# Reordering the drain of a fused transformer layer and folding its fallback programs into the main block

### What is the reference?

```python
x = x + sparsemax_cross_attention(layernorm(x), ctx)   # 16 heads of 16; sparsemax over 257 keys
x = x + causal_self_attention(layernorm(x))            # 16 heads, softmax over 32 keys
h = layernorm(x)
probs = softmax(h @ router_w.T + router_b)             # 8 experts
best = argmax(probs)                                   # one expert for each token
x = x + (h @ expert_w[best].T + expert_b[best]) * max(probs)
```

### Which lines change?

The drain's calls stand in another order on TensorE, ScalarE and VectorE, with the lists of bank uses to match. The two general programs no longer have blocks of their own: each is a set of functions, one for each engine, that the main block calls at the end of that engine's queue inside one `If` on the flag. On SyncE the `If` stands before the wait for the last stores. One wait before the transpose for the flag is gone. The main block and the second general program share semaphores, which SyncE clears inside the `If`, so only where the programs are needed.

```diff
 ACT_ORDER, tail and end:
-    (("probs", 4), ("turn_first", 3), ("qk", 3), ("attend", 4), ("values", 3), ("last", 2), ("gates", 5), ("scores", 3), ("turn_second", 4)),
-    (("probs", END - 1), ("turn_first", END), ("qk", END), ("values", END), ("scores", END), ("gates", END - 2), ("turn_second", END - 1),
+    (("last", 2), ("probs", 4), ("turn_first", 3), ("qk", 3), ("attend", 4), ("values", 3), ("gates", 5), ("scores", 3), ("turn_second", 4)),
+    (("probs", END - 1), ("turn_first", END), ("qk", END), ("gates", END - 2), ("scores", END), ("turn_second", END - 1), ("values", END),
 DVE_ORDER, tail:
-    ... (("y", 3), ("route", 5), ("proj", 4), ("bias", 5), ("scores", 3)),
+    ... (("y", 3), ("route", 5), ("proj", 4), ("scores", 3), ("bias", 5)),
...
 sync:
         for g in (END - 2, END - 1, END):
             store(g)
+        sp.wait_ge(flag_made, 2)
+        with needed(sp):
...
+            cross[0](sp)
+            rest[0](sp)
         sp.wait_ge(stored[0], NG // 2 * 16)
         sp.wait_ge(stored[1], NG // 2 * 16)
...
@@ tensor @@
             step(k)
         for k in TAIL:
             old, first, second, third = k - 2, k - 3, k - 4, k - 5
+            experts(third, 0)
+            turn_last(old)
             project(first)
-            route(third)
-            experts(third, 0)
             turn(old, 1, 0)
             turn(old, 1, 1)
+            route(third)
             turn_probs(second)
             output(old, 0)
+            experts(third, 1)
             turn_first(first)
             turn(old, 2, 0)
             turn(old, 2, 1)
             project_queries(first)
             output(old, 1)
-            experts(third, 1)
-            attend(second)
             turn(old, 3, 0)
             turn(old, 3, 1)
             output(old, 2)
+            attend(second)
+            experts(third, 2)
             project_values(first)
-            experts(third, 2)
-            turn_last(old)
             output(old, 3)
             project_out(second)
             turn_gates(third)
             if there(old + 1):
                 turn(old + 1, 0, 0)
                 turn(old + 1, 0, 1)
+            self_scores(first)
+            experts(third, 3)
+            turn_second(second)
             gate_biases(third)
-            experts(third, 3)
-            self_scores(first)
-            turn_second(second)
+        experts(END - 2, 0)
         project(END)
+        turn_probs(END - 1)
         route(END - 2)
-        experts(END - 2, 0)
-        turn_probs(END - 1)
+        experts(END - 2, 1)
         turn_first(END)
-        experts(END - 2, 1)
         attend(END - 1)
         project_queries(END)
+        project_out(END - 1)
+        turn_gates(END - 2)
         experts(END - 2, 2)
-        project_out(END - 1)
-        project_values(END)
+        self_scores(END)
         experts(END - 2, 3)
-        self_scores(END)
-        turn_gates(END - 2)
         turn_second(END - 1)
         gate_biases(END - 2)
-        route(END - 1)
+        project_values(END)
         experts(END - 1, 0)
         turn_probs(END)
+        route(END - 1)
         experts(END - 1, 1)
         attend(END)
         experts(END - 1, 2)
         project_out(END)
         turn_gates(END - 1)
-        gate_biases(END - 1)
         experts(END - 1, 3)
         pe.wait_ge(least_made, 1)
-        pe.wait_ge(attend_kept, NG - FREE_ATTEND)
         nc.tensor.transpose(o_ps[0:1, 0:P], least[:, :], ident[:, :]).then_inc(flag_turned, 1)
+        gate_biases(END - 1)
         turn_second(END)
         route(END)
         experts(END, 0)
...
         experts(END, 2)
         gate_biases(END)
         experts(END, 3)
+        pe.wait_ge(flag_made, 2)
+        with needed(pe):
+            pe.wait_ge(e_emptied, NG * 4)
+            pe.wait_ge(dve_bank_emptied, len(DVE_USES))
+            pe.sem_inc(ended, 1)
+            pe.wait_ge(ended, 6)
+            cross[2](pe)
+            rest[2](pe)
+        pe.nop()
 
             @block.scalar
             def _(act):
...
@@ scalar @@
         for k in TAIL:
             last, old, first, second, third = k - 1, k - 2, k - 3, k - 4, k - 5
             some = lambda what, *r: what(last, range(*r)) if there(last) else None
+            keep_last(old)
             exponentials(second)
-            route_exponentials(third)
             some(exact_excess, 0, 4)
             keep_turned(old, 1, 0)
             keep_turned(old, 1, 1)
+            route_exponentials(third)
             keep_probs(second)
-            some(exact_excess, 4, 6)
             keep_output(old, 0)
+            some(exact_excess, 4, 8)
             keep_first(first)
-            some(exact_excess, 6, 8)
             keep_turned(old, 2, 0)
             keep_turned(old, 2, 1)
             keep_queries(first)
+            keep_output(old, 1)
             some(exact_excess, 8, 11)
-            keep_output(old, 1)
+            keep_turned(old, 3, 0)
+            keep_turned(old, 3, 1)
+            keep_output(old, 2)
             some(exact_excess, 11, 14)
             keep_attended(second)
             some(exact_excess, 14, 16)
-            keep_turned(old, 3, 0)
-            keep_turned(old, 3, 1)
-            keep_output(old, 2)
             keep_self_values(first)
             some(weights, 0, 4)
-            keep_last(old)
             keep_output(old, 3)
-            some(weights, 4, 8)
             keep_gates(third)
             if there(last):
                 keep_turned(last, 0, 0)
                 keep_turned(last, 0, 1)
-            some(weights, 8, 12)
+            some(weights, 4, 12)
             keep_second(second)
             some(weights, 12, 16)
         exponentials(END - 1)
+        keep_probs(END - 1)
         route_exponentials(END - 2)
-        keep_probs(END - 1)
         keep_first(END)
         keep_attended(END - 1)
         keep_queries(END)
-        keep_self_values(END)
         keep_gates(END - 2)
         keep_second(END - 1)
         exponentials(END)
+        keep_self_values(END)
+        keep_probs(END)
         route_exponentials(END - 1)
-        keep_probs(END)
         keep_attended(END)
         keep_gates(END - 1)
         keep_second(END)
         route_exponentials(END)
         keep_gates(END)
+        act.wait_ge(flag_made, 2)
+        with needed(act):
+            act.wait_ge(act_bank_emptied, len(ACT_USES))
+            act.wait_ge(attend_kept, NG - FREE_ATTEND)
+            act.sem_inc(ended, 1)
+            act.wait_ge(ended, 6)
+            cross[3](act)
+            rest[3](act)
+        act.nop()
 
             @block.vector
             def _(dve):
@@ vector @@
 
         for k in TAIL:
             first, second, third = k - 3, k - 4, k - 5
-            mask_scores(second)
-            largest_scores(second)
-            subtract_largest(second)
+            if k == TAIL[0]:
+                mask_scores(second)
+                largest_scores(second)
+                subtract_largest(second)
+            sum_probs(second)
+            invert_sums(second)
+            normalise_probs(second)
             add_output(first)
             first_statistics(first)
             first_moments(first)
             logits(third)
             likeliest(third)
-            sum_probs(second)
-            invert_sums(second)
-            normalise_probs(second)
             normalise_first(first)
             for j in range(4):
                 gates(third, j)
             add_bias_of_projection(first)
             for e in range(6):
                 combine(third, e)
-            add_attended(second)
-            second_statistics(second)
-            second_moments(second)
             if k == TAIL[-1]:
                 dve.wait_ge(checked, 3 * NG)
                 v.tensor_scalar(ok[:, :], miss[:, :], TOL * TOL, None, ALU.is_le).then_inc(ok_made, 1)
                 dve.wait_ge(ok_made, 1)
                 v.tensor_reduce(least[:, :], ok[:, :], AX.X, ALU.min).then_inc(least_made, 1)
+            add_attended(second)
+            second_statistics(second)
+            second_moments(second)
+            mask_scores(first)
             normalise_second(second)
+            largest_scores(first)
+            subtract_largest(first)
             combine(third, 6)
             combine(third, 7)
             add_biases(third)
-        mask_scores(END - 1)
-        largest_scores(END - 1)
-        subtract_largest(END - 1)
+        sum_probs(END - 1)
+        invert_sums(END - 1)
+        normalise_probs(END - 1)
         add_output(END)
         first_statistics(END)
         first_moments(END)
         logits(END - 2)
         likeliest(END - 2)
-        sum_probs(END - 1)
-        invert_sums(END - 1)
-        normalise_probs(END - 1)
         normalise_first(END)
         for j in range(4):
             gates(END - 2, j)
         add_bias_of_projection(END)
-        for e in range(6):
+        for e in range(4):
             combine(END - 2, e)
         add_attended(END - 1)
```

(237 more changed lines are left out.)

961 lines of the change are left out of this document (390 added, 571 removed).

### Where does the old version spend its time?

How to read it: one execution, slowest core, us unless ns; L and a number is a source line. 1 busy time by engine, 2 the same in 40 slices (tenths; PEclk the granted TensorE clock), 3 DMA queues, 4 the chain that set the end, 5 groups by cost and what they waited for, 6 DMA issues and landing times.

```text
span 835.4 us, 22145 instructions
## 1 busy us (share of the span) xinstructions
PE 727.1 (87%) x7295; PEld 521.4 (62%) x7295; DVE 682.2 (82%) x3005; ACT 597.3 (72%) x2015; POOL 105.0 (13%) x365
## 2 busy tenths in 40 slices
PE   2979666879799999999999999999999777788883
PEld 1546455667677777777776767676777555565541
DVE  5439999998969999999999999999999997232542
ACT  1444879888778888888888797979797858852410
POOL 1000010011102020202011111111111113110100
PEclk9999998999999999999999999999999989988987
DMA  7305310202020202030303030302010100000000
GB/s 258 101 27 150 123 58 4 64 9 65 14 64 12 75 12 74 10 76 11 76 10 76 9 77 10 76 11 75 10 21 9 20 9 13 15 2 7 1 13 11
DMA packets 73900, 36.79 MB, mean 44 GB/s; under 512 B 67305, under 2 KB 69746, under 8 KB 71602
## 3 DMA queue, kind: packets, MB, share of 16 engines
q1 hardware_dynamic: 72336, 34.09, 15.5%
q10 hardware_dynamic: 1442, 1.19, 0.4%
HBM read 25.55 MB, written 4.46 MB: 36 GB/s over the span
## 4 chain that ended last, share of the span: by engine, by line
PE 50%; DVE 30%; ACT 7%; issue 3%; SPq 2%; DMA 0%; POOL 0%; DVEq 0%; ACTq 0%
DVE junk_v L1354 15%; PE expert_ps L877 7%; PE quad_ps L661 7%; PE quad_ps L675 6%; PE quad_ps L719 4%; PE z_ps L792 3%; PE z_ps L771 3%; DVE top L1308 3%; PE quad_ps L877 2%; PE o_ps L732 2%; PE quad_ps L698 2%; PE z_ps L753 2%; PE z_ps L820 1%; ACT s_sb L1080 1%; PE z_ps L747 1%
## 5 line engine op out<-in xcount | busy, mean ns | idle before, releaser
L1354 DVE SCALAR_TENSOR_TENSOR junk_v<-s_sb,tau 128x257 bf16<-128x257 f32 x512 | 221.6, 481 | 1.1
L1080 ACT ACTIVATE s_sb<-s_sb,neg 128x257 f32<-128x257 f32 x256 | 133.1, 534 | 4.3 <-POOL neg L559 4.1
L1072 ACT ACTIVATE junk_a<-s_sb,neg 128x257 bf16<-128x257 f32 x256 | 128.4, 504 | 5.4 <-DVE neg L1388 5.4
L661 PE MATMUL quad_ps<-ctx_sb,wk 128*128 128x257 f32 x448 | 112.3, 395 | 6.8 <-ACT s_sb L1029 6.8
L1308 DVE MAX8 top<-s_sb 128x8 f32<-128x257 f32 x256 | 96.4, 413 | 19.9 <-ACT s_sb L1029 19.9
L1354 DVE SCALAR_TENSOR_TENSOR junk_v<-s_sb,low 128x257 bf16<-128x257 f32 x256 | 109.6, 483 | 0.6
L661 PEld LDWEIGHTS quad_ps<-ctx_sb,wk 128*128 128x128 f32 x448 | 85.2, 201 | 19.4 <-ACT s_sb L1029 6.9
L877 PE MATMUL expert_ps<-f_w_exp,f_xt 128*128 128x512 f32 x192 | 95.7, 621 | 0.0
L675 PE MATMUL quad_ps<-wv,ctx_sb 128*128 128x256 f32 x352 | 87.7, 392 | 0.6 <-ACT a_t L1037 0.6
L1037 ACT ACTIVATE a_t<-quad_ps 128x512 f32<-128x512 f32 x128 | 69.9, 602 | 18.2 <-PE quad_ps L719 17.8
L719 PE MATMUL quad_ps<-ident,s_sb 128*128 128x128 f32 x512 | 71.5, 286 | 13.0 <-issue 6.4
(11 more groups left out here) (191 smaller groups left out, 1304.9 us busy)
## 6 DMA issues: line engine op xcount, KB each, us to landing
ctx_sb<-in_ctx_t SPq DMA_DIRECT2D x16, 1028.0 KB, 5.2
x_sb<-in_x SPq DMA_DIRECT2D x4, 512.0 KB, 5.6
queries<-q_t SPq DMA_DIRECT2D x4, 512.0 KB, 3.1
q_bd<-queries SPq DMA_DIRECT2D x128, 16.0 KB, 1.8
f_w_exp<-in_w_exp SPq DMA_DIRECT2D x1, 2048.0 KB
al_wide<-al_t SPq DMA_DIRECT2D x128, 1.0 KB
out_x<-f_acc SPq DMA_DIRECT2D x16, 128.0 KB, 4.2
f_bd<-f_q SPq DMA_DIRECT2D x112, 16.0 KB, 1.9
```

The costliest lines, as they stand in the source:

```text
L661: mm = nc.tensor.matmul(key_bank(g, m)[:, 0:LK], wk[:, c, m * P:(m + 1) * P], ctx_sb[:, g % 2, b, c, :], start=(c == 0), stop=(c == NC - 1))
L1072: nc.scalar.activation(junk_a[:, r % JUNK, :], s_sb[:, g % 3, r // T, r % T, 0:LK], ACT.Relu, bias=neg4[:, g % 2, r:r + 1], accum_out=f4[: ...
L1080: ins = nc.scalar.activation(row, row, ACT.Relu, bias=neg5[:, g % 2, r:r + 1], accum_out=weight_sum[:, g % 2, r:r + 1])
L1354: newton.post(v.scalar_tensor_tensor(junk_v[:, r % JUNK, :], row, t[:, 0, r:r + 1], row, ALU.is_gt, ALU.mult, accum_out=total[:, 0, r:r + 1]))
```

### How fast was the old version?

| | |
|---|---|
| time, median of 3 runs | 836.93 us (835.19 to 838.36) |
| time of the profiled execution | 837.28 us |
| span of the profiled execution | 835.4 us |
| TensorE busy (share of the span) | 727.1 us (87%) |
| VectorE busy | 682.2 us (82%) |
| ScalarE busy | 597.3 us (72%) |
| GpSimd busy | 105.0 us (13%) |
| mean granted TensorE clock | 0.962 of full speed |

### What was expected?

The forecast took the end's jump rounds and, in the drain, TensorE's 11.7 us of idle time as what could be saved: 836.9 - 6 - 3 = 827.9 us, predicted as 828 us, between 823 and 833.

### Did it help?

Faster: a run takes 2.9% less time than it did.

The changed kernel takes 811.92 us (median of 4 runs, 811.34 to 813.38), beside 836.23 us for the kernel before on the same chip: a ratio of 0.9709, with a 95% interval of 0.9685 to 0.9733. That is 24.3 us less, where 9 us were forecast (6 us at the end, 3 us in the drain).

A forecast was written before the change was run, and what follows sets the result against it.

The forecast's parts named there:

- The drain, forecast at 3 us: Drain, 739.0 to 822.6 us: rearranging what waits, with no work removed, saves 3 us.
- the 11.7 us: Drain: TensorE is busy 71.9 of 83.6 us; its idle 11.7 us are the most the order can bring.
- a quarter of them: Drain: share of TensorE's idle 11.7 us taken as gained, 3 us, since the chain keeps its length.
- The rows that the forecast quoted: Drain from 739.0 to 822.6 us: TensorE busy 27.98 + 17.08 + 11.25 + 15.59, 71.9 us out of 83.6.
- The chain stays as long as it was: Drain: the chain from projection to normalisation to experts keeps its length, so only a quarter, 3 us, is gained.
- The end, forecast at 6 us: After the last arithmetic, 12.8 us without a busy engine: one jump per engine saves 6 us.
- the two rounds of load, jump and meet: Run's end: about 8.8 us, SyncE waiting 4.2 and 4.6 us for TensorE's queue in the skipped general programs' blocks.
- one round of 3 to 4 us: Run's end: VectorE's jump begins only after its last combine, so some 3 to 4 us stay visible, partly beside the store.
- The feared way to a slower kernel: Drain, VectorE: early mask delays experts about 2 us in five steps; 10 us lost, 6 gained, 841 us; slower 0.04.

The follow-up runs named there:

- the fold alone: General programs folded into the main block, drain calls in the old order, against the kernel before: 827.9 us beside 835.18 us, ratio 0.9894.

### Why was the prediction wrong?

The measured 24.3 us have two causes that act apart. The main one is the order of the drain: its trace went from 125.3 to 111.0 us, 14.3 us less, and with the new order alone the kernel took 822.7 us beside 835.2 us (ratio 0.983). In the old order TensorE stood still in front of the self attention's scores, and behind each such stall its clock fell to the lower of its two levels (mean 0.77 and 0.76 in the two stretches). With the idle time filled by matmuls that nothing reads, and no wait removed, the old order took 826.65 us beside 836.85 us. The other cause is the fold, 9.3 us in the trace: with the fold alone the kernel took 827.9 us beside 835.2 us (ratio 0.989), with the drain as long as before.

**The drain, forecast at 3 us, is the step that failed.** The forecast said that the most the order could bring were the 11.7 us in which TensorE stood idle between 739 us and the last combine, and took a quarter of them. That bound was wrong twice.

- Busy time was taken as fixed. It is not: TensorE's busy time in the drain fell from 104.96 to 98.04 us with the same matmuls, because many had run at the lower of the clock's two levels (1.2 instead of 2.4 GHz). In the two steps of the drain's loop TensorE stood idle for 1.7 and 2.1 us in front of the scores and 0.9 us more behind them; the granted clock of these stretches was 0.77 and 0.76, and the eight matmuls of the next projection took 3.62 us both times, not 1.9 us. The rows that the forecast quoted had clocks of 0.74 and 0.90 in them, and it put no price on them. With 16 of the useless matmuls added in three such stretches, the clock stayed at full speed there. The Trainium skill tells of this in another kernel, in "TensorE: Matmul & The Clock Gate", section "A second HAM failure mode: psum-queue depth-cycling" (HAM is that page's name for the monitor that sets the clock): short idle spells between groups of matmuls let the clock swing between half and full, and throughput suffers. The traces here agree: 0.76 to 0.78 in three stretches before, 1.00 in the same three after.
- The drain was measured too late. It begins where the last thresholds are found, at 697 us; from there TensorE was idle for 20.3 us, of which the change removed 7.4 us.

From the event at 738 us on, near where the forecast began to count, the change made 9.0 us: 3.1 us of idle time (12.25 to 9.15 us) and 5.9 us of busy time (71.95 to 66.04 us), of which some 2 us are four of the experts' matmuls that the new order runs before that point. So a quarter of the idle time is about what went there; no row stood behind the quarter, so that part is luck. Missing were the busy time and the 5.3 us ahead of that event.

**"The chain stays as long as it was" was wrong as well.** The scores of the next group shared a bank with the experts' bias and stood behind it, and the bias stood behind the last two combines on VectorE; behind the scores, a turn and the next projection waited for their mask. Only because of that order did two groups that need nothing of each other follow one another. With the scores ahead of the bias in the loop's two steps, their mask and largest value moved with them and no other call, the kernel took 827.9 us beside 835.2 us, and the drain 7.2 us less: half of what the whole order gives. This gain and that of the useless matmuls should not be added: both cure the same two stalls, and no run has both.

By stretches, the order's 14.3 us are 7.4 us from the first stall to the end of the second loop step's stall, 2.9 us ahead of them in the first drain step, and 5.7 us from the first residual of group 15 to its second (33.57 to 27.87 us), less 1.7 us lost in the last stretch. Which of the moves outside the loop's stalls does what was not isolated.

**The end, forecast at 6 us, was mis-sized: it gave 9.3 us.** The forecast priced the two rounds of load, jump and meet at 8.8 us, by SyncE's waits in them, and left one round of 3 to 4 us visible, since VectorE's own jump can only begin after its last combine. That round is there as forecast: VectorE's queue is the last to arrive, 3.3 us behind its last combine, and the end is 3.6 us long. What was off is what goes with it. The old rounds took 5.2 and 5.4 us from the first load of the flag to the release, 1.8 us more than SyncE waited in them, and the 2.2 us ahead of them, for the last store and the main block's own end, now run wholly beside VectorE's round: the store is issued at 806.55 us and takes 1.9 us to land, the span ends at 810.1 us. The longest piece of an old round was TensorE's jump, 3.9 and 4.3 us; it now starts 1.6 us before the last combine ends. With all jumps of the changed kernel held back until the store had landed, TensorE's jump took 4.4 us, the end was 7.55 us long, and the kernel took 815.2 us.

The Trainium skill says in "Runtime: NRT & Kernel Launch", section "Instruction fetch mechanics", that a taken branch out of the code that was fetched ahead must first fetch its target by DMA. The traces fit that without proving it: from the first load of the flag to the end, the queues that fetch instructions moved 10 packets for the two rounds of the kernel before and 7 for the one round after.

**The feared way to a slower kernel** was that the mask of the next scores, now ahead of the second normalisation on VectorE, would hold back the experts by 2 us a step. VectorE does wait 2.8 us for those scores in the first drain step and normalises behind the mask, but TensorE has the last experts of the older group to run meanwhile, and that stretch is 2.5 us shorter than before.

### What carries over to other kernels?

Before an idle share is used as a bound for what an order can give, look at the granted clock of the same stretch: where it is below full, part of the busy time can go together with the gaps, as 6.9 us did here. In an in-order queue, look for two independent groups that are tied by one shared bank, and let the one with the longer chain behind it go first. Work that must be done at the end but is rarely needed, as a jump over a fallback, belongs into each engine's queue as soon as its condition is known, beside the last work and the last store, and not behind a meeting point.

### What was not expected of the hardware?

Behind an idle spell of 1.72 us the granted clock fell from 1.00 to 0.50 while the next matmuls ran. TensorE's last stretch is still caught by it after the change (clock 0.81): behind waits for a normalisation and for a freed bank, the first experts of group 15 take twice as long as the third (3.76 us for four matmuls, against 1.88 us):

```profile
792.27 0.44 PE L882 MATMUL z_ps<-ident,f_xn 128*128 128x128 f32 x2 [1.25 <-DVE f_xn L1535]
793.80 0.99 PE L889 MATMUL z_ps<-f_w_rt,f_xt 128*128 128x8 f32 x4 [1.10 <-DVE f_acc L1590]
794.65 3.76 PE L913 MATMUL expert_ps<-f_w_exp,f_xt 128*128 128x512 f32 x4
...
801.06 1.88 PE L913 MATMUL quad_ps<-f_w_exp,f_xt 128*128 128x512 f32 x4
```

Matmuls that nothing reads can pay: 16 of them in the gaps made the old order 1.1% faster, and 33 left its median where it was, since they held back the work behind them.

And a jump over code that isn't needed is not cheap on TensorE: its compare-and-branch took 3.7 to 4.4 us in the kernels before and after and with the jumps held back. VectorE's took 0.08 us, but its queue reached the end of the block only 2.8 to 3.5 us behind it.
